# Graph attention on eight cores: a score bank's injection and a residual add change engines, and one load changes its place in the queue

### Which function is being tuned?

```python
h0 = jnp.maximum(_layernorm(x, axis=-1), 0.0)             # x: 8192 x 256, adj: 8192 x 8192
h = (h0 @ W.T).reshape(n, H, D)                           # H = 8 heads, D = 32
s_src = jnp.einsum('nhd,hd->nh', h, a_src)
s_dst = jnp.einsum('nhd,hd->nh', h, a_dst)
attn = s_src[:, None, :] + s_dst[None, :, :]
attn = attn + adj[:, :, None] * We[:, 0] + be
attn = jnp.where((adj > 0)[:, :, None], attn, -jnp.inf)
attn = jax.nn.softmax(jax.nn.leaky_relu(attn, 0.2), axis=1)
out = x + jnp.einsum('ijh,jhd->ihd', attn, h).reshape(n, H * D) + h0 @ Wr.T + br
```

### What was edited?

VectorE writes the last 512 columns (one PSUM bank) of each injection from unit 2 on, right after the last score of unit u - 2, and ScalarE the columns before them. The residual add of a block's second half goes from VectorE to GpSimd for the first three blocks. SyncE issues the load of unit 2's adjacency rows ahead of the last quarter's stores and no longer in the sorted list behind them. Two waits, on a new semaphore, go with it.

```diff
@@ load_raw(u), SyncE
                     sp.wait_ge(injected, u - 1)
+                    if u >= 4:
+                        sp.wait_ge(last_injected, u - 3)
@@ SyncE
             store_table(NB - 1)
+            load_raw(2)
             store_quarter(NQ - 1)
...
-            due = [(slot(u - 2, 0) + 1, load_raw, u) for u in range(2, NU)]
+            due = [(slot(u - 2, 0) + 1, load_raw, u) for u in range(3, NU)]
@@ finish(n), GpSimd
                 gp.tensor_tensor(first, first, resid[:, :, 0:G * D], ALU.add).then_inc(result_ready, 1)
+                if n < NIB - 1:
+                    gp.wait_ge(result_raw, 2 * n + 2)
+                    last = result[:, :, G * D:]
+                    gp.tensor_tensor(last, last, resid[:, :, G * D:], ALU.add).then_inc(result_ready, 1)
@@ inject(u), ScalarE
+                size -= 2 * IB if u >= 2 else 0
                 nc.scalar.activation(V[u % 2][:, 0:size], raw[:, u % 2].rearrange("p t i -> p (t i)")[:, 0:size],
                                      ACT.Copy, scale=KAPPA).then_inc(injected, 1)
@@ VectorE
+            def inject_last(u):
+                end = size_of(u) * IB
+                dve.wait_ge(adj_here[u % 2], 16 * (u // 2 + 1))
+                if u % UB == 4 and u > UB:
+                    dve.wait_ge(turn_wiped, u // UB)
+                dve.wait_ge(e_ready, OP[(u - 2, H - 1)] + 1)
+                v.tensor_scalar(V[u % 2][:, end - 2 * IB:end],
+                                raw[:, u % 2].rearrange("p t i -> p (t i)")[:, end - 2 * IB:end], KAPPA, None, ALU.mult)\
+                 .then_inc(last_injected, 1)
@@ turned_sums(n, step), VectorE
-                if r == 1:
+                if r == 1 and n >= NIB - 1:
 
                     dve.wait_ge(resid_here, 16 * n + 16)
@@ VectorE
             for k, (u, m) in enumerate(ORDER):
                 score(k, u, m)
+                if m == H - 1 and u + 2 < NU:
+                    inject_last(u + 2)
@@ row(u, m), TensorE
                     pe.wait_ge(injected, u + 1)
+                    if u >= 2:
+                        pe.wait_ge(last_injected, u - 1)
```

More of the change, by code:

```diff
@@ L303, in gat_layer @@
         first_ready = sem("first_ready")
+        last_injected = sem("last_injected")
         first_scored = sem("first_scored")
```

### What did one profiled run look like?

The page is one execution under the profiler, slowest core; times in us unless marked ns, Lnnn a source line. Parts: engine busy times, 40 slices in busy tenths (PEclk is TensorE's granted clock), DMA queues, the critical chain, the costliest instruction groups (busy, mean ns, idle before and its releaser), DMA issues.

```text
span 842.3 us, 24563 instructions; the slowest of 8 cores (833.8 to 842.3 us)
## 1 busy us (share of the span) xinstructions
PE 743.9 (88%) x10756; PEld 328.6 (39%) x10756; DVE 696.8 (83%) x768; ACT 670.9 (80%) x660; POOL 606.2 (72%) x362
## 2 busy tenths in 40 slices
PE   4786885387999999989999998999999989999995
PEld 2564672032334433333344333333433333334332
DVE  4688864285999888989998988899989888999891
ACT  2485883285999889879998988799989888999881
POOL 3125651479998877999887878899777889897700
PEclk7998999598999999999999999899999999999998
DMA  6979679132423433344343432443334334333200
GB/s 170 295 186 235 179 209 223 34 118 90 121 82 114 130 112 93 110 119 121 103 119 107 131 107 73 130 137 108 85 107 130 110 103 132 107 106 106 83 28 18
DMA packets 111243, 102.52 MB, mean 122 GB/s; under 512 B 16152, under 2 KB 110360, under 8 KB 111128
## 3 DMA queue, kind: packets, MB, share of 16 engines
q1 hardware_dynamic: 111128, 100.87, 42.0%
HBM read 80.77 MB, written 20.09 MB: 120 GB/s over the span
## 4 chain that ended last, share of the span: by engine, by line
PE 39%; DVE 37%; ACT 8%; issue 5%; DMA 5%; POOL 4%; SPq 1%; DVEq 0%; ACTq 0%; POOLq 0%
DVE ps L1010 30%; PE den_bank L1247 14%; PE num_bank L1250 12%; PE v L1223 8%; ACT v L720 6%; DMA ps<-in_x_dram 3%; PE v L1169 2%; DVE logits L852 2%; DVE ps L788 1%; DMA table_dram<-stage 1%; ACT ps L726 1%; POOL tbl L553 1%; POOL tbl L556 1%; DVE stage L1043 0%; DMA raw<-in_adj_dram 0%
## 5 line engine op out<-in xcount | busy, mean ns | idle before, releaser
L1010 DVE SCALAR_TENSOR_TENSOR ps<-v,tbl 128x1536 f32<-128x1536 f32 (+2 forms) x389 | 590.0, 1556 | 80.3 <-PE v L1223 52.6
L726 ACT ACTIVATE ps<-ps,shift 128x1536 f32<-128x1536 f32 (+1 forms) x384 | 529.2, 1426 | 83.9 <-DVE ps L1010 69.4
L1250 PE MATMUL num_bank<-ps,table 128*32 128x256 f32 x4096 | 262.5, 386 | 0.0
L1247 PE MATMUL den_bank<-ps,table 128*2 128x256 f32 x4096 | 259.2, 383 | 0.0
L1223 PE MATMUL v<-drow,sel 27*128 27x256 bf16 x2048 | 153.6, 276 | 55.3 <-DVE ps L1010 28.4
L556 POOL TENSOR_TENSOR tbl<-tbl,pen 128x1536 f32<-128x1536 f32 (+1 forms) x48 | 150.3, 3131 | 3.7
L553 POOL TENSOR_TENSOR tbl<-pen,raw 128x1536 f32<-128x1536 f32 (+1 forms) x48 | 149.8, 3122 | 3.8
L1250 PEld LDWEIGHTS num_bank<-ps,table 128*32 128x32 f32 x4096 | 114.4, 110 | 97.2 <-issue 40.5
L1247 PEld LDWEIGHTS den_bank<-ps,table 128*2 128x2 f32 x4096 | 88.5, 84 | 113.4 <-issue 41.8
L1223 PEld LDWEIGHTS v<-drow,sel 27*128 27x128 bf16 x2048 | 44.3, 92 | 221.5 <-issue 105.8
L550 POOL TENSOR_SCALAR tbl<-raw 128x1536 f32<-128x1536 f32 (+1 forms) x48 | 64.0, 1332 | 62.7 <-DVE ps L1010 60.4
(11 more groups left out here) (122 smaller groups left out, 230.3 us busy)
## 6 DMA issues: line engine op xcount, KB each, us to landing
table<-table_dram SPq DMA_DIRECT2D x128, 268.0 KB, 3.6
raw<-in_adj_dram SPq DMA_DIRECT2D x32, 768.0 KB, 4.5
table_dram<-stage SPq DMA_DIRECT2D x16, 536.0 KB, 6.3
plain_dram<-tbl SPq DMA_DIRECT2D x16, 512.0 KB, 6.1
raw<-in_adj_dram SPq DMA_DIRECT2D x16, 512.0 KB, 4.0
ps<-in_x_dram SPq DMA_DIRECT2D x3, 2048.0 KB, 22.0
sel<-col_dram SPq DMA_DIRECT2D x256, 6.0 KB
ps<-in_x_dram SPq DMA_DIRECT2D x1, 1024.0 KB, 15.7
```

The source lines that it names most:

```text
L726: nc.scalar.activation(here, here, ACT.Exp, bias=shift[:, m:m + 1], scale=scales[m]).then_inc(p_ready, 1)
L1010: ins = v.scalar_tensor_tensor(ps[:, u % 2, m, lo:hi], V[u % 2][:, lo:hi], 0.0, tbl[:, u % TBL_RING, bass.ds(which[m], 1), lo:hi].rearrang ...
L1247: ins = mm(DEN[g * D:g * D + 2, :], table[:, s, j, C + 3 * g + part:C + 3 * g + part + 2], p, start=False, stop=False, skip_group_check=True)
L1250: ins = mm(NUM[part][g * D:(g + 1) * D, :], table[:, s, j, m * D:(m + 1) * D], p, start=False, stop=False, skip_group_check=True)
```

### How fast was the old version?

| | |
|---|---|
| time, median of 3 runs (range) | 843.46 us (840.72 to 845.07) |
| the profiled execution's own time | 844.16 us |
| its span, on the slowest core (all cores) | 842.3 us (833.8 to 842.3) |
| PE, DVE, ACT, POOL busy | 743.9, 696.8, 670.9, 606.2 us |
| the chain that ended last | PE 39%, DVE 37%, ACT 8%, issue 5%, DMA 5%, POOL 4% |
| scores, L1010 DVE | 389 instructions, 590.0 us, mean 1556 ns |
| injections, L720 ACT | 48 instructions, 62.8 us, mean 1309 ns; 1.46 us for 1536 columns, 1.01 us for 1024 |
| five scores of 1536 columns without a gap, L1010 DVE | 8.40 us, 1.68 us each |
| PE busy in each 100 us from 300 to 800 us | 94.86, 97.93, 94.84, 95.94, 96.34 us |
| DVE busy in the same stretches | 89.67, 91.67, 91.40, 87.95, 93.17 us |

### Faster or slower?

Run time went down by 2.7%.

The changed kernel took 821.79 us (median of 4 runs, 819.76 to 822.76) beside 844.27 us for the kernel before in the same session: a ratio of 0.9734, with a 95% interval of 0.9694 to 0.9774. The profiled execution took 822.76 us, with a span of 821.0 us on its slowest core, core 0.

The account below looks back on a forecast made before the run. TensorE (about 96% busy), with VectorE at about 91%, was taken to pace the steady part and GpSimd's tables the start; 843.5 - 8 (start) - 2 (split) - 2 (add) = 831.5 us, predicted as 832, range 823 to 843.

Parts of the forecast that it names:

- the residual add leaves VectorE three times, just where it is late: 2 us: Block turns: moving the 1.21 us residual add off VectorE three times, where it is late, gains 2 us.
- the injection's split: Steady part: ScalarE's injections shorten by about 0.45 us at 46 units, VectorE pays 30 us in all; net 2 us gained.
- The start: Unit 2's early load brings its tables 11 us earlier, unit 3's about 9; VectorE's table waits mostly go: 8 to 9 us.
- The way to the slower side: Steady part: VectorE, as full as TensorE, puts 25 of its 30 us on the chain: about 854 us; chance of slower 0.11.

### Why was the prediction wrong?

**The outcome and its cause.** The change took 22.5 us (844.27 to 821.79). The largest part, 10.1 us, lies in the three block turns, the two units in which the finished block's sums are divided and given their residual: 90.25 us together before, 80.17 after. Over half of what they gained, 5.4 us, is TensorE's clock, which no longer falls there. 5.8 us lie in the other units, 5.2 at the start and 0.5 at the end; the stage ahead of unit 1's first score took 0.5 us more. The prediction was 832 us, with 823 as its lower end. Its direction and its places were right; all three terms of its sum were mis-sized, two too low and one too high, and the one that failed most missed a mechanism.

**The step that failed most: "the residual add leaves VectorE three times, just where it is late: 2 us".** With the add moved and the injection left whole on ScalarE, the turns fell from 90.25 to 81.44 us, 8.8 for the add alone; with the injection split already there, moving the add took off 6.5 us (86.68 to 80.17). Two things make up the 8.8.

- The add lies on the path almost in full. A turn in which TensorE's clock holds takes 28.27 us with it on VectorE and 27.15 without, so 3 x 1.12 = 3.4 us. The prediction had discounted it to 2. Nor are the 1.21 us all work: with no GpSimd operation beside it, in the last block, the same add took 0.43 us, and beside one it ended 0.28 to 0.29 us after the GpSimd operation in all 24 turns, so that about 0.8 us of each reads as a wait for GpSimd; no run took that wait away by itself.
- TensorE's clock, which the prediction left out although the trace showed it. The late scores made TensorE wait 2.44 us for the injection, and in 22 of the 24 turns (three on each of eight cores) its granted clock then fell from 2.4 to 1.2 GHz. On core 1 it was 0.50 from 525 to 530 us, and the six matmuls of a row took 0.61 us in place of 0.39. Turns without the fall took 28.3 us, the others 29.7 to 31.2. With that wait filled by 11 matmuls of zeros and nothing else changed in the kernel before, every turn took 28.3 us and the 43 units took 5.4 us less. 3.4 and 5.4 are the 8.8. After the change TensorE waits 0.90 us there and the clock reads 1.00 in every stretch from 190 to 800 us. The Trainium skill (TensorE: Matmul & The Clock Gate, Part 1, The HAM clock gate) says that a monitor sets the clock, in two states, by how busy TensorE has been lately; the trace agrees, with 0.5 and 1.0 as the only levels recorded.

**The second: the injection's split was put at 2 us net and is worth 6.7.** With the injection whole on ScalarE and the rest of the change kept, injections 4 to 47 took 577.86 us against 571.14. (With the residual add left on VectorE the split is worth 9.1 us, as either change alone shortens TensorE's wait in the turns.) The mechanism was right, and the sum did not follow it. The prediction said that the six-tile units give the gain of 0.45 us back and the four-tile units keep theirs; 13 of the 43 units are of four tiles, and 13 x 0.45 is already 5.9 us, not 2. So it is measured: the five intervals in which only six-tile units are worked (injections 4 to 9, and likewise in the other blocks) gave 0.2 us in each of the four blocks, 0.79 in all; the stretches with the four-tile units gave 4.66, and the turns, which hold four-tile units too, 1.27. VectorE's steady round of six-tile units after the change reads, on core 0:

```profile
397.00 0.69 DVE L1031 TENSOR_SCALAR v<-raw 128x512 f32<-128x512 f32 x1
397.61 8.40 DVE L1019 SCALAR_TENSOR_TENSOR ps<-v,tbl 128x1536 f32<-128x1536 f32 x5
406.12 0.69 DVE L1031 TENSOR_SCALAR v<-raw 128x512 f32<-128x512 f32 x1
406.72 18.39 DVE L1019 SCALAR_TENSOR_TENSOR ps<-v,tbl 128x1536 f32<-128x1536 f32 x11
425.22 0.69 DVE L1031 TENSOR_SCALAR v<-raw 128x512 f32<-128x512 f32 x1
```

Sixteen scores and two injections take 28.22 us (397.00 to 425.22), with VectorE idle for 0.11 us before each injection alone: it paces these units now. Before, two six-tile units took 28.24 us in the mean (injections 5 to 9, 56.47 us for four intervals), so next to nothing was gained there. The injection delays the next score by 0.60 us; the prediction had put 0.65.

**The start: "8 to 9 us" was the right gross sum and the wrong net.** Measured are 5.2 us, and unit 2's load put back behind the stores alone cost the same 5.1. The waits of 3.27 and 6.43 us for the tables did go. But a GpSimd that no longer stands idle runs beside VectorE's last split, and three of its small operations, which read and write SBUF, took 1.08, 1.15 and 2.33 us in place of 0.23, 0.29 and 0.23, each ending with a GpSimd operation. That is 3.8 us, and it also held the stores and the load of unit 3's rows in the queue behind them. When GpSimd was made to wait for VectorE's split, the stage fell by a further 4.1 us, to 9.3 below that of the kernel before. So the gross gain was there, and the neglected collision took almost half of it. The residual add in the turns, with both inputs in SBUF, shows the same pattern.

The Trainium skill (SBUF — State Buffer, Who interferes with whom) says that VectorE and GpSimd share a pair of SBUF ports, that VectorE's casts can need it and its operations with two SBUF inputs collide with GpSimd's reads, and that the later of the two is blocked until the other has finished. The trace agrees: each of the three started after the GpSimd operation that it ended with. The same section says that a VectorE operation with at most one SBUF input, outside the modes that use both port pairs, does not contend with GpSimd. Again the trace agrees: the 46 injections of VectorE, from SBUF to PSUM, took 0.694 to 0.697 us, with GpSimd busy beside 45 of them.

**The way to the slower side.** That VectorE, now as full as TensorE, would put 25 us on the chain didn't happen. Its load rose from 91% to 95% of the steady part (453.9 and 475.8 us of 500 on core 1), but its idle time was made of waits for TensorE's rows (41.4 us of 46.1 on that core), and these fell to 14.1 us. With the add moved and the injection whole on ScalarE they were still 36.3, so it is the split that shortened them.

### What carries over to other kernels?

Where TensorE stands idle for a few us in a steady pipeline, read the granted clock of the next few us as well: a small delay on another engine may be paid a second time at half clock. A shortened wait returns both, a filled one the second. Before an idle stretch of GpSimd is filled, look at what VectorE does in that stretch, since small casts and additions in SBUF that were cheap last until the GpSimd operation beside them ends; and where such an operation is long in the trace, look first for what runs beside it. Work moved to an engine that is nearly full isn't lost if it replaces a wait of that engine: compare the two engines' rounds for each size of unit, not their shares, and multiply what a unit keeps by the number of such units.

### What did the runs show of the hardware?

- An idle time of 2.44 to 2.50 us let TensorE's clock fall in 22 of 24 turns and not in two (core 0 and core 5, first turn); waits of 0.9 us (the changed kernel) and 1.3 us (the injection whole on ScalarE) let it fall in none of 48. After 2.0 us (the add back on VectorE) it fell in 15 turns of 24.
- VectorE's injection of 512 columns from SBUF to PSUM took 0.695 us whatever GpSimd did, while casts of 128 columns within SBUF took from 0.23 to 2.33 us by what GpSimd did, and an addition of 256 columns within SBUF 0.43 us or 1.20 to 1.28.
- Between executions the stage that reads and normalizes x ends 152 to 170 us into the span, core by core, while injections 4 to 47 took the same time to 0.2 us on all eight cores in four of the kernels, the changed one among them. The whole time hides changes of a few us that one stage shows clearly.
